# Natural-row pass of a four-layer graph kernel: chunk sums in two PSUM tiles, later normalisation steps

## The diff under test

Before, the four chunks of the natural-row pass all sum into `psP`, and the sum is copied out after tile 1 of the next chunk; `psT` takes the turned rows of the norm. After, the chunks alternate between `psT` and `psP`, the copy stands after tile 4, and the turned rows go to `psQ`, which `w_top` also writes (so `turn` of a later chunk waits for `g_out`). The two sum tiles swap roles in the later passes. The steps move: `rows` from (4, 5) to (6, 7), `add` from (7, 9) to (11, 13), `stats` from (11, 13) to (15, 17), `aggregate` from (14, 16) to (18, 20), `norm` from (18, 20) to (23, 25), and `w_top_out` of the second half into the chunk after the next. The steps of the first pass's last slab and of the last chunk move in the same manner.

```diff
--- before.py
+++ after.py
@@ -268,10 +268,12 @@
         PARTS = [v for v, (p, c, Js, both) in enumerate(VISITS) if len(Js) < SL]
 
 
-        AFTER0 = dict(rows=(4, 5), add=(7, 10), stats=(9, 12), aggregate=(11, 14), norm=(15, 18), split=(17, 20))
-        AFTER1 = dict(rows=(4, 5), add=(7, 9), stats=(11, 13), aggregate=(14, 16), norm=(18, 20), turn=(21, 23),
-                      turn_out=(23, 25), w_top=(25, 27), w_top_out=(28, 30))
-        LAST1 = dict(AFTER1, stats=(10, 13), aggregate=(12, 15), norm=(16, 19), split=(18, 21))
+        COPY1 = 4
+        AFTER0 = dict(rows=(6, 9), update=(4, 8), add=(11, 14), stats=(13, 16), aggregate=(15, 18), norm=(20, 23),
+                      split=(21, 24))
+        AFTER1 = dict(rows=(6, 7), add=(11, 13), stats=(15, 17), aggregate=(18, 20), norm=(23, 25), turn=(22, 24),
+                      turn_out=(27, 29), w_top=(26, 28), w_top_out=(31, 33))
+        LAST1 = dict(AFTER1, add=(11, 12), stats=(13, 14), aggregate=(15, 16), norm=(20, 21), split=(21, 22))
         STEPS2 = dict(copy=(2, 2), part=(4, 4), rows=(4, 5), add=(6, 8), stats=(10, 12), aggregate=(13, 15),
                       norm=(17, 19), split=(18, 20))
         STEPS3 = dict(copy=(2, 2), part=(4, 4), rows=(4, 5), add=(6, 7),
@@ -324,7 +326,11 @@
         def product_of(v):
 
 
-            return psP if v % 2 == 0 else psT
+            return psT if v % 2 == 0 else psP
+
+        def chunk_sum(oc):
+
+            return psT if oc % 2 == 0 else psP
 
         def chunks_done(v):
 
@@ -638,7 +644,7 @@
                         norm_group(2, 2 * (c - 1) + i)
                     if k == AFTER1["turn_out"][i]:
                         act.wait_ge(ht_done, 2 * (c - 1) + i + 1)
-                        act.activation(norm_view(i), psT[:, i, :], ACT.Copy).then_inc(ht_out, 1)
+                        act.activation(norm_view(i), psQ[:, i, :], ACT.Copy).then_inc(ht_out, 1)
                     if k == AFTER1["w_top_out"][i]:
 
                         act.wait_ge(g_done, 2 * (c - 1) + i + 1)
@@ -663,15 +669,17 @@
 
                         act.wait_ge(a_used, n - turn1(k) + 1)
                     act.activation(hi_at(PLACES1[k]), tile1(oc, k), ACT.Copy).then_inc(a_hi, 1)
-                    if k == 1:
+                    if k == COPY1:
                         if lead:
                             copy_product(psP, SL, (nat_used, SL * SLOTS))
                         else:
 
-                            copy_product(psP, SL + oc, (a_used, oc * T))
+                            copy_product(chunk_sum(oc - 1), SL + oc, (a_used, oc * T))
                     if lead:
                         lead_splits(1, k)
                     else:
+                        if oc > 1:
+                            transposed_norms(oc - 1, k + T)
                         transposed_norms(oc, k)
                     if last and k % GT == 3 and 2 <= k // GT < NG - 2:
 
@@ -695,10 +703,12 @@
                     act.activation(hi_at(place2(n)), tile2(n), ACT.Copy).then_inc(a_hi, 1)
                 if n < T:
 
-                    if n == 1:
-
-                        copy_product(psP, 2 * SL, (a_used, base(2)))
+                    if n == COPY1:
+
+                        copy_product(chunk_sum(SL - 1), 2 * SL, (a_used, base(2)))
                     lead_splits(2, n)
+                    transposed_norms(SL - 1, n + T)
+                if n < T + COPY1:
                     transposed_norms(SL, n)
                 v = due(n, "copy", 0)
                 if v is not None:
@@ -939,7 +949,7 @@
                     dve.wait_ge(cs_sum, SL)
                     dve.reciprocal(c1_raw[:, :], cs[:, :]).then_inc(c1_step, 1)
                 for i in range(2):
-                    if k == 4 + 2 * i:
+                    if k == AFTER0["update"][i]:
                         row_update(NG - 2 + i)
                     col = N - WIDE + i * BANK
                     if k == AFTER0["add"][i]:
@@ -1215,7 +1225,7 @@
                     pe.wait_ge(e_used, 2 * SL + NG - 4)
                     row_product(G % 2, lambda t: acc[:, G * BANK + t * P:G * BANK + (t + 1) * P], wi)
                 for i in range(2):
-                    if k == 4 + i:
+                    if k == AFTER0["rows"][i]:
                         pe.wait_ge(p_out, 2 * SL - 1 + i)
 
                         pe.wait_ge(e_used, 2 * SL + NG - 3 + i)
@@ -1224,7 +1234,7 @@
             def last_chunk(c, k):
 
                 for i in range(2):
-                    if k == 4 + i:
+                    if k == AFTER1["rows"][i]:
                         pe.wait_ge(p_out, 2 * (SL + c) - 1 + i)
 
                         pe.wait_ge(e_used, E0 + 2 * (c - 1) + i - 1)
@@ -1234,9 +1244,12 @@
                         end.then_inc(e_done, 1)
                     if k == AFTER1["turn"][i]:
                         pe.wait_ge(hn_ok, LN2 + 2 * (c - 1) + i + 1)
+                        if c > 1:
+
+                            pe.wait_ge(g_out, 2 * (c - 2) + i + 1)
                         first = (2 * (c - 1) + i) * BANK
                         for t in range(GT):
-                            end = pe.transpose(psT[:, i, t * P:(t + 1) * P], acc[:, first + t * P:first + (t + 1) * P], ident[:, :])
+                            end = pe.transpose(psQ[:, i, t * P:(t + 1) * P], acc[:, first + t * P:first + (t + 1) * P], ident[:, :])
                         end.then_inc(ht_done, 1)
                     if k == AFTER1["w_top"][i]:
                         pe.wait_ge(ht_out, 2 * (c - 1) + i + 1)
@@ -1251,7 +1264,11 @@
 
                         pe.wait_ge(hs_lo, NG + k // GT + 1)
                     pe.wait_ge(a_lo, oc * T + k + 1)
-                    tile_product(k, PLACES1[k], k == 0, k == T - 1, SL + oc).then_inc(a_used, 1)
+                    if lead and k == 0:
+
+                        pe.wait_ge(t_out, 2 * SLOTS * SL)
+                    tile_product(k, PLACES1[k], k == 0, k == T - 1, None if lead else SL + oc - 1,
+                                 chunk_sum(oc)).then_inc(a_used, 1)
                     if lead:
                         last_of_pass0(k)
                     else:
@@ -1285,10 +1302,7 @@
                         u_hi, u_lo = (g_hi, g_lo) if p == 2 else (h_hi, h_lo)
                         both_banks(psQ, place2(n), u_hi[:, k * P:(k + 1) * P], u_lo[:, k * P:(k + 1) * P], opens, last)
                     w_hi, w_lo = (g_hi, g_lo) if p == 3 else (h_hi, h_lo)
-                    if first and v == 1:
-
-                        pe.wait_ge(ht_out, 2 * SL)
-                    tile_product(k, place2(n), first, last, None if v == 1 else chunks_done(max(v - 2, -1)),
+                    tile_product(k, place2(n), first, last, chunks_done(v - 2),
                                  product_of(v), w_hi, w_lo).then_inc(a_used, 1)
                 if n < T:
```

## The computation

```python
h = relu(layernorm(x));  x = x + (adj / rowsum) @ h @ W_in + (adj.T / colsum) @ h @ W_out
h = relu(layernorm(x));  x = x + (adj.T @ h) / colsum
h = relu(layernorm(x));  x = x + concat([h, adj @ h]) @ weight
h = relu(layernorm(x))
x1 = swish((adj @ h) @ W + b);  x2 = swish((adj @ x1) @ W + b);  x = x + x2
```

## Baseline

| | before |
|---|---|
| median of 3 | 1271.91 us (1270.79 to 1272.4) |
| profiled execution, its time and its span | 1270.93 us, 1269.1 us |
| TensorE busy | 1233.1 us (97%) |
| VectorE busy | 977.3 us (77%) |
| ScalarE busy | 890.3 us (70%) |
| GpSimd busy | 119.2 us (9%) |
| granted TensorE clock, mean | 0.996 |
| HBM traffic | 291.90 MB read, 69.21 MB written |

### Profiler output for the unedited kernel

The page is one execution under the profiler, slowest core; times in us unless marked ns, Lnnn a source line. Parts: engine busy times, 40 slices in busy tenths (PEclk is TensorE's granted clock), DMA queues, the critical chain, the costliest instruction groups (busy, mean ns, idle before and its releaser), DMA issues.

```text
span 1269.1 us, 16306 instructions
## 1 busy us (share of the span) xinstructions
PE 1233.1 (97%) x6080; PEld 1021.1 (80%) x6080; DVE 977.3 (77%) x1262; ACT 890.3 (70%) x1474; POOL 119.2 (9%) x164
## 2 busy tenths in 40 slices
PE   6999999999999999999999999999998999999998
PEld 5888888888888887787787787888887888888886
DVE  7998777787777888997888989574646956449887
ACT  5777777777777888777787787565536745348774
POOL 1010000000000223202112211010101000000000
PEclk9999999999999999999999999999998999999999
DMA  9877778878878977999999998785656868658794
GB/s 290 304 290 287 266 269 292 298 267 299 299 266 314 340 290 277 307 341 319 305 316 310 328 345 324 256 300 198 239 194 229 305 229 297 256 212 326 267 391 170
DMA packets 116655, 362.17 MB, mean 285 GB/s; under 512 B 5728, under 2 KB 12640, under 8 KB 116576
## 3 DMA queue, kind: packets, MB, share of 16 engines
q1 hardware_dynamic: 112352, 359.03, 78.9%
q10 hardware_dynamic: 4224, 2.10, 0.6%
HBM read 291.90 MB, written 69.21 MB: 285 GB/s over the span
## 4 chain that ended last, share of the span: by engine, by line
PE 45%; DVE 8%; ACT 3%; issue 2%; POOL 2%; POOLq 0%; ACTq 0%; DVEq 0%
PE psP L1116 12%; PE psT L1116 8%; PE psQ L1116 6%; PE psP L1118 6%; PE psT L1118 4%; PE psQ L1118 3%; DVE lo L1002 3%; PE psE L1127 1%; DVE lo L1031 1%; ACT acc L544 1%; ACT hi L665 1%; DVE x L790 1%; DVE hj_lo L1002 1%; DVE stats L754 1%; ACT hi L695 1%
## 5 line engine op out<-in xcount | busy, mean ns | idle before, releaser
L1031 DVE TENSOR_TENSOR lo<-raw,hi 128x1024 fp32r<-128x1024 f32 x231 | 276.7, 1221 | 117.4 <-ACT hi L695 116.7
L695 ACT ACTIVATE hi<-raw 128x1024 fp32r<-128x1024 f32 x231 | 240.5, 1057 | 127.9 <-PE psT L1118 75.5
L1116 PE MATMUL psP<-hi,h_hi 128*128 128x512 f32 x614 | 205.3, 415 | 6.9 <-DVE lo L1002 3.6
L878 DVE TENSOR_TENSOR lo<-stage,hi 128x1024 fp32r<-128x1024 f32 x128 | 156.2, 1220 | 70.2 <-ACT hi L592 69.3
L1116 PE MATMUL psP<-lo,h_hi 128*128 128x512 f32 x614 | 190.8, 392 | 0.0
L1118 PE MATMUL psP<-hi,h_lo 128*128 128x512 f32 x614 | 189.5, 390 | 0.0
L818 DVE TENSOR_TENSOR lo<-raw,hi 128x1024 fp32r<-128x1024 f32 x128 | 155.7, 1216 | 5.2 <-ACT hi L558 5.2
L584 ACT ACTIVATE stage<-psT 128x512 f32<-128x512 f32 x256 | 148.8, 587 | 8.9 <-PE psT L1162 8.1
L1162 PE MATMUL psT<-ident,raw 128*128 128x128 f32 x1024 | 134.2, 274 | 12.5 <-DMA raw<-in_adj_dram 12.4
L592 ACT ACTIVATE hi<-stage 128x1024 fp32r<-128x1024 f32 x72 | 76.2, 1058 | 97.5 <-PE psQ L1092 97.3
L1162 PEld LDWEIGHTS psT<-ident,raw 128*128 128x128 f32 x1024 | 119.5, 141 | 29.0 <-issue 13.0
(11 more groups left out here) (194 smaller groups left out, 1855.0 us busy)
## 6 DMA issues: line engine op xcount, KB each, us to landing
raw<-adjT_scratch SPq DMA_DIRECT2D x144, 1024.0 KB, 5.1
raw<-in_adj_dram SPq DMA_DIRECT2D x124, 1024.0 KB, 7.5
adjT_scratch<-stage SPq DMA_DIRECT2D x64, 1024.0 KB, 5.2
keep<-in_adj_dram SPq DMA_DIRECT2D x4, 1024.0 KB, 11.4
keep<-adjT_scratch SPq DMA_DIRECT2D x3, 1024.0 KB, 4.9
out_dram<-x ACTq DMA_DIRECT2D x8, 256.0 KB, 4.5
acc<-adjT_scratch SPq DMA_DIRECT2D x1, 1024.0 KB, 7.2
x<-in_x_dram SPq DMA_DIRECT2D x2, 256.0 KB, 3.2
```

Source lines behind the costliest of these rows:

```text
L695: act.activation(hi_at(place2(n)), tile2(n), ACT.Copy).then_inc(a_hi, 1)
L878: dve.tensor_tensor(lo_t, t_dst(q), f32(hi_t), ALU.subtract).then_inc(t_lo, 1)
L1031: dve.tensor_tensor(lo_at(place2(n)), tile2(n), f32(hi_at(place2(n))), ALU.subtract).then_inc(a_lo, 1)
L1116: pe.matmul(dst[:, b, :], wh, m[:, half[b]], start=opens, stop=False)
```

## Timing with the edit

The edit saved 0.53% of the run time.

| | before | after |
|---|---|---|
| median | 1271.35 us (1268.58 to 1272.4, 4 runs) | 1263.91 us (1261.94 to 1264.57, 4 runs) |
| ratio after to before | | 0.9947, 95% interval 0.9934 to 0.9961 |
| profiled execution, its span | 1269.1 us | 1261.6 us |
| TensorE busy | 1233.1 us | 1226.7 us |

The account below looks back on a forecast made before the run. TensorE was taken to set the pace, stopping only for late `lo` tiles; 5 us of waits plus 1.5 us at hand-overs, 6.5 us, off 1271.9 us gave 1265.4 us, range 1261 to 1271.

Parts of the forecast that it names:

- Late factors as the cause: Natural-row pass: ScalarE waits 3.64 us for GpSimd's factors and rounds no tile meanwhile, so TensorE stands idle for 1.87 us.
- step 1: `norm` five tiles behind `aggregate` instead of four: ScalarE's 3.64 us wait falls to 2.2 us or less, TensorE's idle to 0.4.
- step 2: Natural-row pass and the steps behind it: of TensorE's 8.9 us of waits for late `lo` tiles, 5 us are saved.
- Step 3: Chunk hand-overs: the copy finds its sum ready and the next product need not wait, 0.3 us at each of five, 1.5 us.
- What might have eaten it: One stretch of the pass: DMA share already 0.97 at 342 GB/s, so a faster TensorE may meet late tiles; no size given.
- The way to a slower time: `LAST1`'s norms back to back at tiles 20 and 21, loads late too: TensorE stalls some 4 us more, 1276 us; slower 0.06.

## Looking back

### Why the prediction was right

The predicted 1265.4 us (1271.9 less 6.5) lies 1.5 us above the measured 1263.9 us; the kernel became 0.53% faster, 6.7 us by the ratio (7.4 us by the medians). Late factors as the cause were right. That the sum came so near was in part luck: the extra tile that it reasoned from and the other moved steps, which it counted only as help with the shorter waits, do the same work twice (step 1), and its term of 5 us stands for listed waits of which 2.4 us went (step 2).

**The main cause.** The layernorm of a chunk's result is carried out between the tiles of the next chunk (that of chunk 4 between those of the first visit, the first 32 tiles of the third pass). ScalarE came to `norm` before GpSimd had made its factors, rounded no tile while it waited, and TensorE ran out of tiles. The change made ScalarE come later than the factors in chunks 2 and 3. That this wait is the cause there is shown by runs: with the factors replaced by a constant, so that `norm` waits for nothing from GpSimd, the old kernel became 9.0 us faster, and chunks 2 and 3 shrank by 1.73 and 2.90 us. The new kernel's gain in these two chunks is 2.25 and 3.39 us; two kernels that both have the constant differ by only 0.51 and 0.49 us there, mostly the borders. So 4.6 us of the 7.2 us that the traces show as won are this wait. Moving `norm` one tile later in the old kernel, with nothing else changed, gave 4.8 us (ratio 0.9962) of the 6.7 us.

Over the whole kernel the factors do not account for the difference so simply. With the constant in both, the new kernel is still 6.2 us faster than the old one, nearly as much as with the factors. Of the 6.0 us that the traces show of it, 2.2 us lie in chunk 1, whose norms took the factors in both, 1.5 us in the borders, and the rest in chunk 4 and the visit behind it. The new kernel wins the wait in chunks 2 and 3 and still pays 5.9 us for late factors in chunk 4 and that visit, where the old one paid 4.4 us.

**Step 1, one more tile takes 1.4 us off the wait of 3.64 us and leaves 0.4 us of TensorE's 1.87 us idle.** The direction was right, the size too small, and in the new kernel the tile was not needed for it: nothing of either is left in that chunk, and with this one tile taken back ScalarE waits 1.24 us there, TensorE doesn't wait, and the chunk takes the same 47.24 us. The whole kernel became 1.5 us slower by it, with intervals that overlap (ratio to before 0.9959 against 0.9947), while the same tile in the old kernel gave 4.8 us. Counted from TensorE's first matmul of the chunk, ScalarE comes to `norm` at 27.98 us instead of 21.51, 6.5 us later, and the factors at 27.95 us instead of 25.11, 2.8 us later. Of the 3.6 us between the two shifts one tile is 1.4 us. Another 1.5 us is that `aggregate` moved four tiles (5.5 us) and ended only 4.0 us later (VectorE was less behind TensorE there), and 1.1 us that GpSimd took 3.70 us instead of 4.84 us; a tile in ScalarE's pace took 0.4 us back.

**Step 2, of 8.9 us of listed waits 5 us are saved.** By the list this was wrong. From chunk 1 to the end of the first visit the listed waits fell from 9.0 us to 6.6 us only, 2.4 us, while those stretches became 8.3 us shorter. A wait costs more than its listed idle time: around the wait of 1.87 us, TensorE's matmuls started 2.04 us late and the next pair another 0.12 us late, so an estimated 0.3 us for each of the seven waits fewer, about 2 us, is not in the list. The borders gave 1.5 us, and the 2.4 us that remain are nearly all delays too short to be listed: over these stretches, what matmuls of 512 columns start later than 0.23 us after the one before, the listed waits and the matmul behind each left out, adds up to 8.3 us before and 4.5 us after, the borders among it.

**Step 3, the borders of the chunks give 0.3 us each, 1.5 us in all.** The sum was right, the size a little small and the count one too high: 0.37 us at each of four borders, 1.5 us. But it isn't won by itself. With the two sum tiles alone, the steps being where they were, the kernel took the same time (ratio 1.0005, 0.9996 to 1.0014). While a late norm ends each chunk's slack, a TensorE that starts 0.37 us sooner waits as much longer: chunks 2 and 4 took 49.49 and 51.69 us with the two tiles alone, 49.48 and 51.70 us before. Only behind the moved steps does the border count. The converse also holds in the measured times: the moved steps with one sum tile gave only 2.0 us, 4.7 us less than the whole change. Of that 1.5 us are the borders and about 2.1 us, by its trace, a stop of that run's own, since the copy and `w_top_out` meet at tile 1 in it, on ScalarE. In its trace GpSimd also took 7.35 and 7.95 us for the factors in chunks 3 and 4. It was no unlucky execution (1269.33 us, with the median of twelve at 1268.29 us), but whether the one sum tile or that stop brings the slow factors about was not tested and stays open.

**What might have eaten it, late loads at a DMA share of already 0.97.** They did not come. In chunks 2 and 3 of the new kernel, where TensorE never waits, the DMA share is 0.94 at 340 GB/s, and in the yet faster one without the factors 344 GB/s, with no wait for a load.

**The way to a slower time, two norms back to back behind the last chunk.** It was there, smaller than feared: the visit behind the last chunk became 0.5 us longer, not 4 us, and was outweighed. The rows of ScalarE and then of TensorE there, after:

```profile
721.98 1.65 ACT L550 ACTIVATE acc<-x,shift,rstd 128x128 f32<-128x128 f32 x4 [3.41 <-POOL shift L488]
...
725.00 1.63 ACT L550 ACTIVATE acc<-x,shift,rstd 128x128 f32<-128x128 f32 x4
```

```profile
725.89 0.73 PE L1126 MATMUL psT<-hi,h_hi 128*128 128x512 f32 x2 [1.57 <-DVE lo L1041]
728.90 0.73 PE L1126 MATMUL psT<-hi,h_hi 128*128 128x512 f32 x2 [1.35 <-DVE lo L1041]
```

One wait for GpSimd and each of the two norms behind it make a stop of TensorE. GpSimd took 5.97 us here, before 4.22 us. This follows the places and is not chance of one execution: in all four profiled kernels with the old places it took 4.21 or 4.22 us, in the four with the new ones 4.88 to 7.34 us. Nor is 0.5 us the most that they cost: with the moved steps and one sum tile the visit took 51.96 us, and with `norm` of the earlier chunks one tile sooner 54.14 us, 3.3 us longer than before, where around a stop of 2.97 us the granted clock was at half for 6.8 us. With the factors taken away this visit shrank by 3.5 us.

### What to carry to other kernels

In a program whose engines run one order each, a step is to stand behind its input by the producer's longest time and not by its usual one, and the room is read from two numbers: when the waiting engine comes there and when the input does, both counted from one event of the engine that sets the pace. A stop taken away ahead of a wait that the other engines' chain sets is given back in that wait; take the later one away first. What a wait costs is read from the length of the whole stage, not from the listed idle time. A stage whose chain became longer, as the last visit here, is to be looked at by itself even when the kernel as a whole became faster. No run here tried a `norm` later still.

### What the runs showed of the hardware

GpSimd's small instructions (128 x 4) took longer the more VectorE worked beside them. While VectorE waited, `var_eps` and `minus_mean` took 0.23 us each; beside VectorE's `lo = raw - hi` (two inputs in SBUF, 1.2 us) they mostly took 1.05 to 1.31 us and ended about 0.1 us behind the end of one; three times they took 3.58 or 3.59 us, one of them (the moved steps with one sum tile, 625.01 to 628.59 us) beside three `lo` in a row (625.05 to 628.51 us), past two places where one ended and the next began. The longest took 4.72 us. With VectorE idle for the 2.73 us up to 627.44 us, in the kernel before:

```profile
624.86 0.23 POOL L476 TENSOR_SCALAR var_eps<-meanvar 128x4 f32<-128x4 f32 x1
627.44 1.23 DVE L1002 TENSOR_TENSOR hj_lo<-raw,hj_hi 128x1024 fp32r<-128x1024 f32 x1 [2.73 <-ACT hj_hi L665]
```

From the end of `aggregate` to the factors of the first half this makes, by chunk:

| us | chunk 2 | chunk 3 | chunk 4 | first visit |
|---|---|---|---|---|
| before | 3.70 | 4.84 | 4.31 | 4.22 |
| after | 3.71 | 3.70 | 6.59 | 5.97 |
| two sum tiles alone | 3.70 | 6.01 | 4.31 | 4.22 |
| new steps, one sum tile | 3.71 | 7.35 | 7.95 | 4.88 |
| after, norm one tile sooner | 3.70 | 3.70 | 6.81 | 7.34 |
| before, norm one tile later | 5.98 | 7.35 | 4.31 | 4.22 |
| before, constant in `norm` | 3.70 | 3.71 | 4.31 | 4.21 |
| after, constant in `norm` | 5.98 | 3.70 | 4.31 | 5.97 |

(The columns are the chunk beside whose tiles the steps stand.) The spans of GpSimd's instructions are rough, but the sum is borne out by when ScalarE goes on. With the same steps at the same tiles, chunk 3 took 50.63 us where the factors took 4.84 us, and 51.82 us where they took 6.01 us. The runs of one kernel lay up to 7.7 us apart.

A long stop of TensorE could cost more than itself. Behind a stop of 3.00 us (the old kernel with `norm` one tile later) the granted clock was at the lower level for 3.4 us, which cost 1.6 us. Behind one of 2.96 us (the two sum tiles alone) it stayed at the upper level, and behind two of 1.25 and 1.55 us close together (the new kernel with `norm` one tile sooner) it was at the lower one for 3.4 us again. So the length of the stop alone does not decide it.

The Trainium skill, "SBUF — State Buffer", section "Who interferes with whom", says that a VectorE instruction with two SBUF inputs contends with a GpSimd instruction that reads SBUF, because its second input comes through a read interface that both share. The rows agree, 0.23 us against 1.05 to 4.72 us for the same instruction; that a waiting GpSimd instruction can be passed over between two such VectorE instructions is what these rows add.
